# The block transpose of the attention sums writes to SBUF instead of PSUM, in a two-layer decoder

**Profile.** The page is one execution under the profiler, slowest core; times in us unless marked ns, Lnnn a source line. Parts: engine busy times, 40 slices in busy tenths (PEclk is TensorE's granted clock), DMA queues, the critical chain, the costliest instruction groups (busy, mean ns, idle before and its releaser), DMA issues.

```text
span 204.9 us, 4594 instructions; the slowest of 8 cores (201.2 to 204.9 us)
## 1 busy us (share of the span) xinstructions
PE 183.5 (90%) x1737; PEld 139.7 (68%) x1737; DVE 125.6 (61%) x369; ACT 93.3 (46%) x248; POOL 82.2 (40%) x120
## 2 busy tenths in 40 slices
PE   0879789999999999999999999989999899989990
PEld 0347544567768999999999776654676554877880
DVE  0347746845686883555755774588448298477764
ACT  2048332277455657756465154411535501945620
POOL 8427441314326669896857341010001301102552
PEclk9999999999999999999999999999999999999997
DMA  5914534422200204080003000132100220000001
GB/s 101 269 53 130 168 112 138 136 75 55 98 0 3 70 0 144 0 279 14 2 34 122 0 6 0 69 137 68 39 3 3 85 77 2 5 3 0 0 3 51
DMA packets 10246, 13.09 MB, mean 64 GB/s; under 512 B 1584, under 2 KB 7664, under 8 KB 10224
## 3 DMA queue, kind: packets, MB, share of 16 engines
q1 hardware_dynamic: 10224, 12.80, 20.5%
HBM read 7.71 MB, written 0.26 MB: 39 GB/s over the span
## 4 chain that ended last, share of the span: by engine, by line
PE 62%; DVE 12%; DMA 10%; SPq 5%; issue 3%; ACT 3%; POOL 2%; DVEq 0%; POOLq 0%; ACTq 0%
PE pair L729 9%; PE pair L577 7%; PE pair L427 7%; PE pair L429 5%; PE pair L750 5%; PE pair L428 5%; DMA q_stack<-parts 4%; PE pair L587 4%; DMA attT<-in_x 4%; PE pair L540 3%; DVE row_max L1049 3%; DMA k_stack<-parts 3%; PE pair L653 2%; PE pair L435 2%; PE pair L573 2%
## 5 line engine op out<-in xcount | busy, mean ns | idle before, releaser
L917 POOL TENSOR_TENSOR work<-work 128x256 f32<-128x256 f32 (+1 forms) x56 | 41.0, 733 | 36.4 <-DVE work L1152 28.8
L427 PE MATMUL pair<-xT_hi,w_lo 128*128 128x256 f32 (+1 forms) x116 | 37.5, 323 | 1.6 <-DVE work L1152 0.9
L832 ACT ACTIVATE work<-pair 128x256 f32<-128x256 f32 (+1 forms) x58 | 22.3, 385 | 30.0 <-PE pair L429 29.8
L1152 DVE SCALAR_TENSOR_TENSOR work<-work,pair 128x256 f32<-128x256 f32 (+1 forms) x58 | 23.7, 415 | 18.8 <-ACT work L833 18.2
L750 PE MATMUL pair<-busy 128*128 128x512 bf16 x117 | 34.9, 394 | 0.0
L1049 DVE TENSOR_REDUCE row_max<-pair 128x8 f32<-128x1024 f32 x24 | 28.5, 1218 | 7.8 <-PE pair L540 7.7
L429 PE MATMUL pair<-xT_lo,w_hi 128*128 128x256 f32 (+1 forms) x116 | 32.6, 281 | 0.0
L428 PE MATMUL pair<-xT_hi,w_hi 128*128 128x256 f32 (+1 forms) x116 | 32.6, 281 | 0.0
L875 POOL TENSOR_TENSOR rstd<-mv,half 128x2 f32<-128x2 f32 x12 | 8.3, 691 | 55.0 <-DVE mv L971 54.8
L811 ACT ACTIVATE work<-pair 128x1024 f32<-128x1024 f32 (+1 forms) x30 | 25.2, 855 | 8.9 <-PE pair L577 8.6
L729 PE MATMUL pair<-plain,work 128*128 128x128 f32 (+1 forms) x192 | 28.0, 275 | 0.0
(11 more groups left out here) (145 smaller groups left out, 261.8 us busy)
## 6 DMA issues: line engine op xcount, KB each, us to landing
raw<-in_split SPq DMA_DIRECT2D x8, 352.0 KB, 3.3
k_stack<-parts SPq DMA_DIRECT2D x18, 128.0 KB, 2.1
q_stack<-parts SPq DMA_DIRECT2D x18, 128.0 KB, 2.1
plain<-in_plain SPq DMA_DIRECT2D x3, 384.0 KB, 3.3
plain<-in_plain SPq DMA_DIRECT2D x2, 320.0 KB, 5.4
raw<-in_split SPq DMA_DIRECT2D x2, 320.0 KB, 3.5
plain<-in_plain SPq DMA_DIRECT2D x2, 256.0 KB, 4.1
plain<-in_plain SPq DMA_DIRECT2D x1, 392.0 KB, 3.6
```

Source lines behind the costliest of these rows:

```text
L427: mm(out, wl, hi, start=True, stop=False)
L832: act_fn(g.gate[0:n, u % DEEP, :], g.GATE[u % 2][0:n, :], ACT.Tanh, scale=0.5)
L917: po.tensor_tensor(g.hidden_of(s, u)[0:n, :], g.gate[0:n, i, :], g.up[0:n, i, :], ALU.mult).then_inc(s.hid.sem, 1)
L1152: stt(g.gate[0:rows, u % DEEP, :], g.gate[0:rows, u % DEEP, :], 1.0, g.GATE[u % 2][0:rows, :], ALU.add, ALU.mult).then_inc(s.silu.sem, 1)
```

**Starting point.**

- time, median of 3 executions: 205.41 us (204.56 to 207.0)
- the profiled execution: 206.66 us
- its span on the slowest core: 204.9 us (all cores: 201.2 to 204.9)
- busy: TensorE matmuls, VectorE, ScalarE, GpSimd: 183.5, 125.6, 93.3, 82.2 us
- mean granted TensorE clock: 0.995 on both dies
- chain that ended last: TensorE, VectorE, DMA: 62%, 12%, 10%

**Reference program.**

```python
# x: (32, 128, 128); 16 heads of 8 columns
scores = jnp.einsum('bhqd,bhkd->bhqk', q, k) * scale
weights = jax.nn.softmax(scores, axis=-1)
out = jnp.einsum('bhqk,bhkd->bhqd', weights, v)
out = out.transpose(0, 2, 1, 3).reshape(B, SQ, E)
return out @ Wo
...
x = _layernorm(x + _L0_attn_ref(...), axis=-1)
x = _layernorm(x + _L0_xattn_ref(...), axis=-1)   # softmax attention
x = _layernorm(x + _L0_ffn_ref(...), axis=-1)
x = _layernorm(x + _L1_attn_ref(...), axis=-1)    # softmax attention
x = _layernorm(x + _L1_xattn_ref(...), axis=-1)   # softmax attention
x = _layernorm(x + _L1_ffn_ref(...), axis=-1)
```

**Modification.** The block transpose of the sums has written its result to the upper half of the same PSUM bank that it reads. It now writes to a new tile in SBUF, `turned`, with a part for each of the two sequences. The reciprocal and the multiplication read it there. Nothing else differs.

```diff
                 s.rden = mine("rden", [128, SEQS, HEADS])
+                s.turned = mine("turned", [128, SEQS, 2 * N])
...
             def heads(s, b):
 
-                return s.pair[1][:, 1 - b, 0:2 * N], s.pair[1][:, 1 - b, 2 * N:4 * N]
+                return s.pair[1][:, 1 - b, 0:2 * N], s.turned[:, b, :]
```

**Outcome.** Change in run time: +0.86%.

The changed kernel takes 208.0 us (median of 20 executions, 205.76 to 214.47) against 205.56 us for the kernel before in 20 executions beside it. The ratio is 1.0086, with a 95% interval of 1.0047 to 1.0125: slower, by a little under 1%. The ratio is smaller than 208.0 / 205.56 = 1.012, because it leaves out the slow executions (over 1.5% above the fastest of their kernel, or with one half of the chip at a lower clock).

A forecast was written before the change was run, and what follows sets the result against it. VectorE's serial chain before the output projection was taken as the bound; 24 to 48 ns for each of twelve sequences, perhaps two thirds on the chain, gave 0.2 to 0.4 us off 205.4 us: 205.1 us, range 203.6 to 206.4 us.

The forecast's parts named there:

- the sum: Three operations in twelve softmax sequences: 24 to 48 ns saved each, 0.3 to 0.6 us; 0.2 to 0.4 us on the chain.
- What bounds the stretch: Between an attention stage's last weighted-sum matmul and its output projection, VectorE alone sets the time; touched operations hold about 12.6 us.
- VectorE's four steps in a row: Transpose, reciprocal, multiplication and second transpose before the output projection, each waiting for the one ahead, gaps some 0.03 us.
- a third of the sequences to be off the chain: Of twelve sequences perhaps two thirds lie on the chain, since the other group's matmuls fill TensorE meanwhile.
- The transpose gains some 16 ns, the reciprocal 4 to 16 ns: Per softmax sequence, from the transpose's output and the reciprocal's input moving from PSUM to SBUF.
- The multiplication gains 4 to 16 ns as well: Per softmax sequence, from the multiplication reading its moved operand in SBUF instead of PSUM.
- Where that estimate came from: Pairs of like operations: 128x256 at 430 ns in PSUM, 426 in SBUF; 128x128 at 355 ns writing PSUM, 339 writing SBUF.
- The way to a slower kernel: New VectorE SBUF traffic meets GpSimd's or transfers': three operations 15% longer, 1.9 us, time 207.3 us; slower by over 1%: 0.06.
- Semaphores and orders stay as they are: Whole kernel: semaphores, each engine's order, the banks TensorE writes and all transfers unchanged; no instruction, wait or element removed.

**Why the prediction was wrong.**

The measured outcome is a loss of 0.9% in the time (ratio 1.0086, interval 1.0047 to 1.0125; medians 208.0 and 205.56 us), and of 1.0 us on a core at full clock, which is one with a mean granted TensorE clock of at least 0.99 (median span 203.2 against 202.2 us). Its main cause: with the transposed sums in SBUF, the multiplication by the reciprocals has both operands in SBUF, and it is held up when a GpSimd operation on whole SBUF tiles (256 or 352 columns here) is under way. Two of the twelve multiplications meet one, and take 0.81 and 0.83 us instead of 0.29. With the reciprocals put into PSUM, so that one operand is outside SBUF again, all twelve took 0.29 us and the cores were back at 202.2 us. With GpSimd's instruction moved out of the way of the first one, that one took 0.29 us with both operands in SBUF, and the cores stood at 202.6 us, halfway.

The prediction was a small gain, to 205.1 us, with a range of 203.6 to 206.4 us, and a chance of 0.85 for no change beyond 1%. The time came out above the range. The ratio did stay within 1%, but as a loss that the sum did not contain, so the 0.85 is no credit to the reasoning. Point by point:

- **What bounds the stretch.** VectorE's four steps in a row, with TensorE waiting behind them. Right in what it means for the time: a delay there comes through. In the kernel before, core 0's chain of the work that ended last passed the first of the two places through TensorE, and yet from the start of the first multiplication to that of the fourth the changed kernel took 12.08 to 12.12 us on the eight cores and the kernel before 11.61 to 11.64 us. And two added transposes of 466 ns in the kernel before, at the places of the two waits, made the cores 0.95 us longer (203.25 against 202.3 us). There is next to no slack, where the prediction took a third of the sequences to be off the chain.
- **The transpose gains some 16 ns, the reciprocal 4 to 16 ns.** Right: 452 to 437 ns, and 256 to 252 ns.
- **The multiplication gains 4 to 16 ns as well.** This is the step that failed. Ten of twelve gained nothing (0.29 us in either place), and two lost 0.52 and 0.54 us. The term for this operation was -0.05 to -0.19 us for twelve; it is +1.06 us.
- **Where that estimate came from.** It set an addition with one operand in PSUM (430 ns) beside a multiplication with both in SBUF (426 ns). The second had started ahead of the GpSimd instruction next to it, so VectorE paid nothing and GpSimd paid. The trace of the kernel before had this to be seen; its core 0 by time:

```profile
15.37 0.70 POOL L888 TENSOR_TENSOR qr<-qn2c,half 128x2 f32<-128x2 f32 x1 [0.90 <-DVE qn2c L1026]
...
16.11 0.43 DVE L1032 TENSOR_TENSOR work<-work,qr 128x256 f32<-128x256 f32 x1 [0.25 <-POOL qr L888]
16.15 0.93 POOL L892 TENSOR_TENSOR kr<-kn2c,half 128x2 f32<-128x2 f32 x1
```

  Two GpSimd operations of one kind and size: 0.70 us alone, 0.93 us when VectorE's operation with two SBUF operands had begun 0.04 us earlier. The other direction, VectorE held up by GpSimd, was there too. Core 0 of the kernel before by time:

```profile
71.04 0.73 POOL L917 TENSOR_TENSOR work<-work 128x256 f32<-128x256 f32 x1 [0.26 <-DVE work L1152]
...
71.23 0.57 DVE L1122 TENSOR_SCALAR rs<-rs 128x2 f32<-128x2 f32 x1
...
183.37 0.69 POOL L875 TENSOR_TENSOR rstd<-mv,half 128x2 f32<-128x2 f32 x1 [6.73 <-DVE mv L971]
...
183.69 0.42 DVE L1164 TENSOR_TENSOR work<-work 128x256 f32<-128x256 f32 x1 [0.18 <-ACT work L842]
...
184.26 0.73 POOL L917 TENSOR_TENSOR work<-work 128x256 f32<-128x256 f32 x1 [0.21 <-DVE work L1164]
...
184.74 0.53 DVE L1164 TENSOR_TENSOR work<-work 128x256 f32<-128x256 f32 x1
```

  The operation on two columns took 0.57 us; beside no GpSimd operation the same line took 0.17 us. The one on 256 columns took 0.53 us instead of its usual 0.42 us. Beside GpSimd's operation on two columns it took 0.42 us, so that one did not hold it up; why is not shown. And GpSimd's 0.94 us subtraction stood beside the multiplication of the attention in the same trace. Together these facts give the two waits.
- **A wait or a lower rate.** In four cases, the two just named in the kernel before and the two long multiplications of the changed kernel, GpSimd's operation had 0.25, 0.54, 0.65 and 0.68 us left when VectorE's began, and VectorE's was 0.11, 0.40, 0.52 and 0.54 us longer than usual. A lower rate would take one share of the time left; the shares run from 0.44 to 0.80. The difference is 0.13 to 0.14 us in all four, as if the operation gets through a fixed first part and then waits for GpSimd's end. That is worked out from the lengths; no run shows the wait by itself.
- **The way to a slower kernel.** The prediction named SBUF traffic of VectorE meeting that of GpSimd, but priced it as a rate: 15% on each of three operations in all twelve sequences, 1.9 us. The engine pair was right and the form wrong. Of the three operations only the multiplication, with both operands in SBUF, became longer, only where GpSimd is at work, and then until shortly after the end of GpSimd's instruction. A block transpose from PSUM into the new tile that began while GpSimd was at work kept its length (0.41 us); the reciprocals did not begin beside a GpSimd operation under way. With SBUF used only in the two attentions of layer 1, where GpSimd is idle beside the multiplications, none of the eight was longer (290 ns) and the cores stood at 202.1 us; with SBUF only in layer 0, two of four were long and the cores stood at 203.4 us.
- **Semaphores and orders stay as they are.** True of the program, but added time came in that no semaphore shows: it lies inside the recorded length of the multiplication.

The remaining part, from 1.0 us on a core to 2.4 us between the medians, is not shown to belong to the change. Cores under a clock of 0.99 were 9% in both kernels. In three of the experiments (the reciprocals in PSUM, SBUF in layer 1 alone, GpSimd's instruction moved) they were 16 to 21%, of 48 or 96 cores each; why is open.

**What to carry to other kernels.**

Before an operand of a VectorE operation moves from PSUM to SBUF, count the tensor operands that are then in SBUF. If both are, look at what GpSimd does at each place in the timeline: beside a GpSimd operation on whole tiles in SBUF, the operation here ended only after GpSimd's did, and on the critical path that was the whole price. A VectorE operation with one tensor operand is not always safe either: one on two columns with everything in SBUF was held up as well. A mean over a group hides it; the shortest, median and longest of the line show it at once. One operand in PSUM was enough to avoid it, as with the reciprocals in the unused half of the bank here.

**What the runs showed of the hardware.**

- A VectorE multiplication of 128x128 with both operands in SBUF ended 0.15 to 0.16 us after the GpSimd instruction (128x352 or 128x256, in SBUF) that was under way when it started, and took 0.81 to 0.83 us; beside no GpSimd instruction it took 0.29 us, the same as with an operand in PSUM.
- Beside the same GpSimd instruction, with the transposed sums in SBUF and the reciprocals in PSUM, it took 0.29 us.
- It goes the other way too: a GpSimd operation on two columns took 0.93 us instead of 0.70 us when VectorE's had started first.
- A VectorE TENSOR_SCALAR on two columns in SBUF took 0.57 us instead of 0.17 us beside a GpSimd operation of 128x256, and a VectorE operation of 128x256 in SBUF took 0.53 us instead of 0.42 us beside the end of one. Beside a GpSimd operation on two columns the latter took 0.42 us.
- The block transpose out of PSUM took 452 ns into PSUM and 437 ns into SBUF. With the tile in SBUF for the eight sequences of layer 1 alone, the cores at full clock stood at 202.1 us against 202.3 us for the kernel before: the tile cost nothing in itself.
